# A mixer kernel on one core: the fill of the results' memory moves from SyncE's DMA queue to a later place in ScalarE's list

## The chip, the core and the metric

The kernel runs on one core of a Trainium2 chip. The metric is the device time of one execution in microseconds, the median of several. "Before" is the kernel as it stands, "the change" is the one edit described below. A profile is one profiled execution; its span runs from the first to the last instruction.

## The reference

For an input `x` of 8 x 256 tokens with 256 features, all float32:

```
xn = layernorm(x)
s  = attn(xn) + xn        h = layernorm(xn)*w + b;  Q,K,V = split(h @ W_in + b_in)
                          Q,K = rope(Q),rope(K);  A = sum over tokens of (K/|K|) * V
                          attn = (A * Q) @ W_out + b_out
g  = silu(moe(xn))        8 experts, each token goes to its best 2;
                          expert: (silu(x@Wg.T) * (x@Wu.T)) @ Wd.T, weighted and summed
out = x + s * g
```

The expert part is computed by the gathered rows only: every token is copied twice into a table sorted by expert, the table is worked through in blocks of 128 rows, and the results are gathered back.

## The kernel before, in words

The 2048 tokens are 16 tiles of 128 partitions x 256 features. Float32 products are made from float32r parts: each operand is split into a high and a low part, and three matmuls stand for one.

The program is written by hand, engine by engine; each engine works its own list in order and semaphores tie the lists together. There are three stages.

1. **Opening.** SyncE (SP) issues the loads of `x`, of weights and of constants. The norms are taken, the tokens turned, routing logits computed, and VectorE works out, for each token and each of its two experts, the slot in the sorted table (`slots`). Two tables lie in device memory: `rows` (39 blocks x 128 rows x 272 values, the sorted copies of the tokens) and `given` (39 x 128 x 256, the experts' results). Both are filled once with a constant before they are used: `rows` by an SP DMA at L348 (semaphore `s_zfill`), `given` by an SP DMA at L356 (`s_gfill`). The constant comes from the tile `zeros`, a view into `dT_l` (part of `parts_j`), which the block loop writes later.
2. **Scatter and attention side by side.** GpSimd (POOL) issues 32 indirect DMAs (`scatter`, L482), 16 for the tokens' first experts and then 16 for the second. Meanwhile TensorE, VectorE and ScalarE do the attention of the 8 batches: per batch `rotate`, `copy_right`, `norms` (ScalarE, L668 and L671), `products`, `mix`. SP loads the second expert's weights (`st_gu` at L374, `st_dn` at L391) and, once the first 16 scatters have landed (`s_scat_lo`), the first four blocks of the table (`early_load`, L381, DMA at L364). The splitting of the first two experts' weights on ScalarE is `high_part` (L682, L686); its parts for expert 1 wait for `s_stgu1`, the semaphore of L374.
3. **Blocks.** 39 jobs of 128 rows. A job on TensorE is: turn the rows (`turn`, L947), gate and up products (`half`, L974, 12 matmuls), turn the hidden values (L983), down product (`down`, L996, 12 matmuls). ScalarE takes `turned` (L676), `silu` (L731), `hidden` (L737), `result` (L742, the copy of the job's result that SP stores into `given` at L368). Jobs 0 to 3 take the early loads; job 4's rows are loaded only after SP has waited at L398 for all 32 scatters (`s_scat_hi`) and for `s_gfill`. After the last jobs POOL gathers the results from `given` (L573, L579), and VectorE and ScalarE finish the output.

ScalarE waits for `s_zfill` and `s_gfill` ahead of `turned(1, 1)`, since the jobs from there on overwrite the tile that the fills read. Its list between the third batch (`b == 2`) and the block loop is: `norms(2)`, `queries_out(3, 1)`, `high_part(0, 4)`, `high_part(0, 5)`, then `copy_right` and `norms` of batches 3 to 7, with `high_part(1, 0)` and `high_part(1, 1)` behind batch 6, `turned(0, 0)` ahead of `norms(7)`, and `high_part(1, 2)`, `high_part(1, 3)` behind it.

Of the kernel before, what the change touches and what calls it, by code (L numbers as in the profile page):

```python
# [7 lines left out]
P = 128  # L8
# [7 lines left out]
B, S, D = 8, 256, 256  # L16
# [8 lines left out]
JOBS = (TOPK * NT * P + E * (P - 1)) // P  # L25
# [44 lines left out]
C_COS = C_UPPER + P  # L70
# [22 lines left out]
def moe_mix_kernel(nc, x, small_w, w_in, b_in, w_out, b_out, w_gu, w_dn, consts, out):  # L93
    with ExitStack() as ctx:
        def sb(name, shape, dt=F32):
            return ctx.enter_context(nc.sbuf_tensor(name, shape, dt))
# [6 lines left out]
        given = nc.dram_tensor("given", [JOBS * P, D], F32, kind="Internal").ap()  # L103
# [20 lines left out]
        cst = sb("cst", [P, C_ALL])  # L124
# [127 lines left out]
        zeros = dT_l[:, 1, 0:3, :].rearrange("p a b -> p (a b)").bitcast(F32)[:, 0:ROW]  # L252
# [41 lines left out]
        def wait(eng, s, n):  # L294

            eng.wait_ge(s, n + CREDIT)

        def start_at_credit(eng, *sems):
            for s in sems:
                eng.sem_inc(s, CREDIT)  # L300
# [29 lines left out]
        @block.sync  # L330
        def _(sp):
            start_at_credit(sp, *s_xg, *s_yst)
            xch = x.rearrange("(t p) d -> p t d", p=P)

            def load_piece(n):
                tiles = slice(GROUPS[n].start, GROUPS[n].stop)
                sp.dma_start(xs[:, tiles, :], xch[:, tiles, :]).then_inc(s_x[n], 16)

            load_piece(0)
            load_piece(1)  # L340
            load_piece(2)
            sp.dma_start(win[:, :, :], w_in).then_inc(s_win, 16)
            load_piece(3)
            load_piece(4)
            sp.dma_start(cst[:, C_UPPER:C_ALL], consts[:, C_UPPER:C_ALL]).then_inc(s_cst, 16)
            sp.dma_start(st_gu[:, :, :], w_gu[:, 0, :, :]).then_inc(s_stgu0, 16)
            sp.wait_ge(s_zero, 1)
            sp.dma_start(rows.rearrange("(j p) d -> p j d", p=P),  # L348
                         zeros.rearrange("p (a d) -> p a d", a=1).broadcast_to([P, JOBS, ROW])
                         ).then_inc(s_zfill, 16)  # L350
            sp.dma_start(wout[:, :, :], w_out).then_inc(s_wout, 16)
            sp.dma_start(bout[:, :], b_out.broadcast_to([P, D])).then_inc(s_bout, 16)

            sp.wait_ge(s_hTp, B)
            sp.dma_start(st_dn, w_dn[:, 0, :, :]).then_inc(s_stdn0, 16)
            sp.dma_start(given.rearrange("(j p) d -> p j d", p=P),  # L356
                         zeros[:, 0:D].rearrange("p (a d) -> p a d", a=1).broadcast_to([P, JOBS, D])
                         ).then_inc(s_gfill, 16)


            def load(j, u):

                wait(sp, s_jx, j - 1)
                sp.dma_start(xg[:, u, :], rows[bass.ds(j * P, P), :]).then_inc(s_xg[u], 16)  # L364

            def store(j, u):
                wait(sp, s_yo, j + 1)
                sp.dma_start(given[bass.ds(j * P, P), :], yo[:, u, :]).then_inc(s_yst[u], 16)  # L368


            sp.wait_ge(s_first_lo, FIRST_GU)

            sp.sem_inc(s_ready, 1)
            sp.dma_start(st_gu[:, :, :], w_gu[:, 1, :, :]).then_inc(s_stgu1, 16)  # L374


            sp.sem_inc(s_all, 1)
            sp.wait_ge(s_jobs, 1)
            rows_needed = [sp.value_load(needed[0:1, j:j + 1], min_val=1, max_val=2) for j in range(AHEAD_LOADS)]
            for n in range(NT // SWAPS):  # L380
                sp.wait_ge(s_scat_lo[n], 16 * SWAPS)  # L381

            def early_load(j):
                sp.wait_ge(s_all, rows_needed[j])
                load(j, j % 2)

            for j in range(2):
                early_load(j)
            sp.wait_ge(s_first_lo, FIRST_PARTS)
            sp.sem_inc(s_ready_dn, 1)  # L390
            sp.dma_start(st_dn, w_dn[:, 1, :, :]).then_inc(s_stdn1, 16)  # L391
            for j in range(2, AHEAD_LOADS):
                early_load(j)
            sp.wait_ge(s_scat_hi, 16 * NT)
            sp.wait_ge(s_gfill, 16)

            def blocks(first, last):
                with sp.Fori(first, last) as i:  # L398
                    for u in range(2):
                        load(2 * i + u + 2, u)  # L400
                        store(2 * (i - 1) + u, u)


            blocks(1, XA_AFTER)
            for n in range(XA_PIECES):
                tiles = slice(4 * n, 4 * n + 4)
                sp.wait_ge(s_yTl, B)
                sp.dma_start(x_again[:, tiles, :], xch[:, tiles, :]).then_inc(s_xa, 16)
                blocks(XA_AFTER + n, XA_AFTER + n + 1)
            blocks(XA_AFTER + XA_PIECES, (JOBS - 3) // 2)  # L410
            load(JOBS - 1, (JOBS - 1) % 2)
            for j in range(JOBS - 5, JOBS):
                store(j, j % 2)

            outs = out.rearrange("(t p) d -> p t d", p=P)
            for n, tiles in enumerate(PIECES):
                sp.wait_ge(s_o, n + 1)
                sp.dma_start(outs[:, tiles, :], x_again[:, tiles, :]).then_inc(s_ost, 16)
            sp.wait_ge(s_ost, 16 * len(PIECES))
# [165 lines left out]
        def _(act):  # L585
# [70 lines left out]
            def copy_right(b):  # L656

                act.wait_ge(s_rot, b + 1)
                past(act, s_prod, b - 1)
                act.activation(kr[:, b % 2, :, :, QTR:P], by_half(k_bank(b)[:, :])[:, :, :, QTR:P],  # L660
                               ACT.Copy).then_inc(s_right, 1)
# [16 lines left out]
            def high_part(e, n):  # L678

                if n < FIRST_GU:  # L680
                    act.wait_ge((s_stgu0, s_stgu1)[e], 16)
                    ins = act.activation(gu_h[:, e, n // 2, (n % 2) * I:(n % 2 + 1) * I],  # L682
                                         st_gu[:, n // 2, (n % 2) * I:(n % 2 + 1) * I], ACT.Copy)
                else:
                    act.wait_ge((s_stdn0, s_stdn1)[e], 16)
                    ins = act.activation(dn_h[:, e, 2 * (n - FIRST_GU):2 * (n - FIRST_GU) + 2, :],  # L686
                                         st_dn[:, 2 * (n - FIRST_GU):2 * (n - FIRST_GU) + 2, :], ACT.Copy)
                ins.then_inc((s_first, s_second_hi)[e], 1)
# [15 lines left out]
            for b in range(1, B):  # L704
                copy_right(b)
                if b == B - 1:
                    turned(0, 0, bank[4])
                norms(b)
                if b == 1:
                    queries_out(2, 0)  # L710
                    queries_out(2, 1)
                    high_part(0, 2)
                    high_part(0, 3)
                    queries_out(3, 0)
                if b == 2:
                    queries_out(3, 1)
                    high_part(0, 4)
                    high_part(0, 5)
                if b >= B - 2:
                    for n in range(2):  # L720
                        high_part(1, 2 * (b - B + 2) + n)

            act.activation(unused[:, 3:4], ones[:, 0:1], ACT.Silu)
            act.wait_ge(s_zfill, 16)
            act.wait_ge(s_gfill, 16)
            turned(1, 1, bank[5])

            def silu(j, u):
# [10 lines left out]
            def result(j, u, round_):  # L739
                wait(act, s_down, j + 1)  # L740
                wait(act, s_yst[u], 16 * round_)
                act.activation(yo[:, u, :], bank[6][:, 0:D], ACT.Copy).then_inc(s_yo, 1)  # L742
# [10 lines left out]
            def mixed_high(b):  # L753
                act.wait_ge(s_qrot, b + 1)
                for k in range(KD):
                    ins = act.activation(hT_h[:, b, :, k, :],
                                         bank[5][:, k * S:(k + 1) * S].rearrange("p (u c) -> p u c", u=TPB),
                                         ACT.Copy, scale=amix[:, KD * b + k:KD * b + k + 1])
                ins.then_inc(s_yTh, 1)
# [8 lines left out]
            for j in range(2 * B):  # L768
                b, u = j // 2, j % 2
                hidden(j, u)  # L770
                if u == 0:
                    raw_queries(b)
                turned(j + 2, u, bank[7])
                silu(j + 1, 1 - u)
                if u == 1:
                    mixed_high(b)
                result(j, u, b)
            with act.Fori(B, (JOBS - 3) // 2) as i:
                for u in range(2):
                    j = 2 * i + u  # L780
# [680 lines left out]
```

## Time and profile before

| What | Value |
|---|---|
| Median of 3 runs | 287.51 us (285.9 to 288.93) |
| The profiled execution's own time | 287.39 us |
| Its span | 285.6 us |
| TensorE busy | 272.1 us, 95% of the span |
| POOL busy | 195.4 us, 68% |
| VectorE busy | 163.2 us, 57% |
| ScalarE busy | 134.0 us, 47% |
| Mean granted TensorE clock | 0.982 of full speed |
| DMA moved | 50.88 MB, mean 178 GB/s |

The profiled execution took 287.39 us, 0.12 us under the median, and its span is 1.79 us shorter than its time. TensorE is busy almost throughout, but its share says nothing of who waits in the first 90 us. The DMA line of the page shows the engines full in the slices up to about 50 us and half busy after that.

### The profile page before, as it was taken

What the parts mean: (1) busy time and instruction counts of PE and PEld (TensorE: products, weight loads), DVE (VectorE), ACT (ScalarE), POOL (GpSimd) and SP (SyncE); (2) the same over time, 40 slices, a digit from 0 to 9 for tenths busy, and PEclk for the clock granted to TensorE, in tenths of its full rate; (3) what the DMA queues carried; (4) which work ended last, traced back from release to release, by engine and by line L of the source; (5) the groups of instructions that cost most, each with busy time, mean ns of one, the idle gap of its engine ahead of it and who ended that gap; (6) DMA issues with size and microseconds to landing.
All of it is one profiled execution on the core that took longest, in us unless ns stands there. A gap on an engine that the chain in (4) does not pass through costs nothing.

```text
span 285.6 us, 6372 instructions
## 1 busy us (share of the span) xinstructions
PE 272.1 (95%) x1704; PEld 240.4 (84%) x1705; DVE 163.2 (57%) x406; ACT 134.0 (47%) x300; POOL 195.4 (68%) x175
## 2 busy tenths in 40 slices
PE   7789999998897999999999999999999999999993
PEld 7457978997785889898989898989898989888992
DVE  3597786697374676766676434343434333333886
ACT  3556856657643645555454434342424243433222
POOL 3879937777789699189698279539509706777760
PEclk9689999999899999999999999999999999999999
DMA  6999999366425626315517315744741114544574
GB/s 203 390 362 350 345 386 356 127 231 219 148 100 150 222 58 205 118 49 195 140 56 213 122 57 158 249 131 134 237 168 56 57 56 130 149 129 122 170 227 149
DMA packets 33938, 50.88 MB, mean 178 GB/s; under 512 B 3073, under 2 KB 29441, under 8 KB 32898
## 3 DMA queue, kind: packets, MB, share of 16 engines
q1 hardware_dynamic: 28832, 32.52, 34.8%
q0 software_dynamic: 4800, 18.09, 20.5%
q8 instruction: 6, 0.10, 0.1%
q10 hardware_dynamic: 290, 0.08, 0.1%
q14 instruction: 10, 0.08, 0.1%
HBM read 28.48 MB, written 22.21 MB: 177 GB/s over the span
## 4 chain that ended last, share of the span: by engine, by line
PE 56%; POOL 21%; issue 9%; DMA 6%; DVE 5%; ACT 1%; POOLq 1%; SPq 0%; DVEq 0%; ACTq 0%
PE bank L974 29%; PE bank L996 15%; POOL rows L482 10%; PE bank L983 4%; POOL xs L579 4%; POOL gu_h L573 3%; POOL gu_l L573 3%; PE bank L947 2%; DMA rows<-xn,slots_i 2%; PE bank L869 2%; DMA xs<-given,slots_i 1%; PE bank L847 1%; PE bank L823 1%; DMA xs<-in_x 1%; ACT work_j L592 1%
## 5 line engine op out<-in xcount | busy, mean ns | idle before, releaser
L974 PE MATMUL bank<-gu_h,parts_j 128*128 x312 | 101.6, 407 | 0.1
L974 PEld LDWEIGHTS bank<-gu_h,parts_j 128*128 128x128 f32 x312 | 56.2, 190 | 10.1 <-issue 0.3
L974 PE MATMUL bank<-gu_l,parts_j 128*128 x156 | 61.6, 395 | 0.0
L1315 DVE TENSOR_TENSOR parts_j<-bank,parts_j 128x512 fp32r<-128x512 f32 x39 | 27.0, 692 | 56.7 <-ACT parts_j L737 56.7
L996 PE MATMUL bank<-dn_h,parts_j 128*128 x312 | 56.9, 280 | 0.3 <-DVE parts_j L1315 0.3
L996 PEld LDWEIGHTS bank<-dn_h,parts_j 128*128 128x128 f32 x312 | 50.3, 188 | 3.5 <-issue 0.5
L742 ACT ACTIVATE work_j<-bank 128x256 f32<-128x256 f32 x39 | 15.0, 385 | 77.6 <-PE bank L996 77.6
L1309 DVE SCALAR_TENSOR_TENSOR work_j<-bank,wrow,work_j 128x512 f32<-128x512 f32 x39 | 29.2, 749 | 37.0 <-PE bank L974 37.0
L510 POOL TENSOR_TENSOR gu_h<-st_gu,ones 128x2048 fp32r<-128x2048 f32 x6 | 21.6, 3600 | 35.5 <-PE bank L996 35.5
L996 PE MATMUL bank<-dn_l,parts_j 128*128 x156 | 43.6, 280 | 0.0
L482 POOL DMA_INDIRECT rows<-xn,slots_i x32 | 32.0, 1001 | 13.5 <-issue 12.4
L974 PEld LDWEIGHTS bank<-gu_l,parts_j 128*128 128x128 f32 x156 | 29.7, 191 | 7.0
L731 ACT ACTIVATE work_j<-bank 128x512 f32<-128x512 f32 x39 | 23.4, 599 | 24.7 <-PE bank L974 24.7
L996 PEld LDWEIGHTS bank<-dn_l,parts_j 128*128 128x128 f32 x156 | 29.2, 187 | 0.0
L528 POOL TENSOR_TENSOR gu_l<-st_gu,gu_h 128x2048 fp32r<-128x2048 f32 x6 | 27.7, 4621 | 0.5
L737 ACT ACTIVATE parts_j<-bank 128x512 fp32r<-128x512 f32 x39 | 23.4, 599 | 2.5 <-issue 0.3
L983 PE MATMUL bank<-cst,work_j 128*128 128x128 f32 x156 | 23.4, 272 | 0.8 <-DVE work_j L1309 0.8
L892 PE MATMUL bank<-win_h,hT 128*128 128x256 f32 x128 | 23.6, 285 | 0.3 <-DVE work_a L1250 0.3
L892 PEld LDWEIGHTS bank<-win_h,hT 128*128 128x128 f32 x128 | 19.6, 188 | 0.6 <-DVE work_a L1250 0.5
L579 POOL DMA_INDIRECT xs<-given,slots_i x16 | 15.6, 972 | 4.9 <-issue 4.9
L983 PEld LDWEIGHTS bank<-cst,work_j 128*128 128x128 f32 x156 | 17.9, 139 | 0.8 <-issue 0.8
L892 PE MATMUL bank<-win_l,hT 128*128 128x256 f32 x64 | 17.9, 279 | 0.0
(170 smaller groups left out, 475.7 us busy)
## 6 DMA issues: line engine op xcount, KB each, us to landing
st_gu<-in_w_gu POOLq DMA_DIRECT2D x6, 1024.0 KB, 5.3
rows<-parts_j SPq DMA_DIRECT2D x1, 5304.0 KB, 27.4
xg<-rows SPq DMA_DIRECT2D x39, 136.0 KB
given<-parts_j SPq DMA_DIRECT2D x1, 4992.0 KB, 22.6
given<-work_j SPq DMA_DIRECT2D x39, 128.0 KB, 1.9
work_j<-in_w_dn POOLq DMA_DIRECT2D x6, 512.0 KB, 4.3
st_gu<-in_w_gu SPq DMA_DIRECT2D x2, 1024.0 KB, 9.0
work_a<-in_x SPq DMA_DIRECT2D x4, 512.0 KB, 4.4
```

Source lines behind the costliest of these rows:

```text
L482: pool.indirect_dma_start(rows, bass.IndirectOffsetOnAxis(slots_i[:, c, t:t + 1], axis=0), xn[:, t, :], None).then_inc(s_scat_hi if c else ...
L510: link(pool.tensor_tensor(out_, in_, one.broadcast_to(shape), ALU.mult))
L528: link(pool.tensor_tensor(lo[:, e % RW, :, :], staged, hi[:, e % RW, :, :].bitcast(F32), ALU.subtract))
L579: pool.indirect_dma_start(y_hi[t], None, given, bass.IndirectOffsetOnAxis(slots_i[:, 1, t:t + 1], axis=0)).then_inc(s_hi[t], 16)
L731: act.activation(sil[:, u, :], bank[u][:, :], ACT.Silu).then_inc(s_sil, 1)
L737: act.activation(dT_h[:, u, :, :], bank[4][:, :], ACT.Copy).then_inc(s_dTh, 1)
L892: ins = pe.matmul(o[:, u * D:(u + 1) * D], a[:, b, u, k, :], c[:, k, lo:hi], start=(k == 0 and m == 0), stop=(k == KD - 1 and m == 2))
L974: ins = pe.matmul(bank[2 * up + u][:, :], a[:, u, k, :], c, start=(n == 0), stop=(n == 3 * KD - 1))
L983: ins = pe.transpose(bank[4][:, c * P:(c + 1) * P], hid[:, u, c * P:(c + 1) * P], ident)
L996: ins = pe.matmul(bank[6][:, 0:D], a[:, u, c, :], b_, start=(n == 0), stop=(n == 3 * KI - 1))
L1309: dve.scalar_tensor_tensor(hid[:, u, :], bank[2 + u][:, :], wrow[:, u:u + 1], sil[:, u, :], ALU.mult, ALU.mult).then_inc(s_hid, 1)
L1315: dve.tensor_tensor(dT_l[:, u, :, :], bank[4][:, :], dT_h[:, u, :, :].bitcast(F32), ALU.subtract).then_inc(s_dT, 1)
```

## The change

The fill of `given` is taken off SP's list, where it stood ahead of the load of the second expert's weights. ScalarE issues it instead, on its own DMA queue, in the third batch's turn. The source is no longer `zeros` but 256 values of the constant tile `cst` (its cosine and sine tables), which nothing overwrites. (Every row of `given` is stored by a job before it is gathered, so the fill's value doesn't reach the output.) ScalarE's wait for `s_gfill` moves from ahead of `turned(1, 1)` to ahead of the first `result`. SP's wait for `s_gfill` at L398 stays.

```diff
@@ block.sync @@
             sp.wait_ge(s_hTp, B)
             sp.dma_start(st_dn, w_dn[:, 0, :, :]).then_inc(s_stdn0, 16)
-            sp.dma_start(given.rearrange("(j p) d -> p j d", p=P),
-                         zeros[:, 0:D].rearrange("p (a d) -> p a d", a=1).broadcast_to([P, JOBS, D])
-                         ).then_inc(s_gfill, 16)
@@ block.scalar @@
                 if b == 2:
                     queries_out(3, 1)
                     high_part(0, 4)
                     high_part(0, 5)
+                if b == 2:
+
+                    act.dma_start(given.rearrange("(j p) d -> p j d", p=P),
+                                  cst[:, C_COS:C_COS + D].rearrange("p (a d) -> p a d", a=1).broadcast_to([P, JOBS, D])
+                                  ).then_inc(s_gfill, 16)
                 if b >= B - 2:
...
             act.wait_ge(s_zfill, 16)
-            act.wait_ge(s_gfill, 16)
             turned(1, 1, bank[5])
...
                 if u == 1:
                     mixed_high(b)
+                if j == 0:
+                    act.wait_ge(s_gfill, 16)
                 result(j, u, b)
```

SP's list, from the load of the first expert's down weights on, before the change. Names are the tiles and tensors of the program; `st_gu<-in_w_gu` is the load of the second expert's weights.

```order
L355 DMA work_j<-in_w_dn 128x1024 [waits s_hTp]
L356 DMA given<-parts_j 128x39x256
L374 DMA st_gu<-in_w_gu 128x2048 [waits s_first_lo]
L379 TENSOR_LOAD needed [waits s_jobs]
L379 ISA x2
```

With the change the DMA at L356 is gone from it, and the load behind it stands directly behind the down weights.

ScalarE's list at the same place of the program as the new DMA, with the change (lines behind 356 are 5 lower in it, so L648 is `queries_out`, L681 `high_part`, L655 `copy_right`):

```order
50 L648 ACTIVATE xs<-bank 128x2x256 [waits s_xn,s_xn_act,s_qp]
51 L681 ACTIVATE dn_h<-work_j 128x512 [waits s_stdn0] x2
52 L716 DMA given<-cst 128x39x256
53 L655 ACTIVATE work_a<-bank 128x4x64 [waits s_prod,s_rot]
54 L663 ACTIVATE work_a,small<-work_a 128x256 [waits s_krec,s_rope,s_right]
```

The DMA stands behind the third batch's `queries_out` and two weight parts, with no wait of its own, and ahead of `copy_right(3)`.

ScalarE's list where the block loop begins, with the change (L730 is `silu`, L736 `hidden`, L741 `result`):

```order
78 L671 ACTIVATE parts_j<-bank 128x256 [waits s_up,s_jT,s_zfill]
79 L730 ACTIVATE work_j<-bank 128x512 [waits s_hid,s_gate]
80 L763 ACTIVATE small<-bank 128x16 [waits s_mix]
81 L681 ACTIVATE dn_h<-work_j 128x512 [waits s_stdn1] x2
82 L736 ACTIVATE parts_j<-bank 128x512 [waits s_down,s_hTq,s_amix]
83 L749 ACTIVATE bank<-xs 128x512 [waits s_jx]
84 L671 ACTIVATE parts_j<-bank 128x256 [waits s_up,s_jT]
85 L730 ACTIVATE work_j<-bank 128x512 [waits s_hid,s_gate]
86 L741 ACTIVATE work_j<-bank 128x256 [waits s_yst0,s_down,s_gfill]
```

Before, the wait for `s_gfill` was on the first of these rows; now it is on the last, `result(0, 0)`.

## Rows read from the trace of the kernel before

**Rows 1.** The chain that ended last: start us, us, what.

```profile
83.33 2.47 DMA rows<-xn,slots_i
...
86.17 2.15 DMA xg<-rows
```

**Rows 2.** Waits of PE, 64 to 90 us: total, times, longest.

```profile
PE bank L947 <- DMA xg<-rows: 2.0, 1, 2.0
```

**Rows 3.** SP in order of time: start us, us, line, operation.

```profile
6.20 0.65 SPq L348 DMA_DIRECT2D rows<-parts_j  x1
6.89 20.22 SPq L351 DMA_DIRECT2D work_a<-in_w_out  x1
...
28.14 0.46 SPq L356 DMA_DIRECT2D given<-parts_j  x1
55.71 0.33 SPq L374 DMA_DIRECT2D st_gu<-in_w_gu  x1
64.42 0.81 SPq L364 DMA_DIRECT2D xg<-rows  x2
```

**Rows 4.** The page's DMA issues: KB each, us from issue to landing.

```profile
rows<-parts_j SPq DMA_DIRECT2D x1, 5304.0 KB, 27.4
...
given<-parts_j SPq DMA_DIRECT2D x1, 4992.0 KB, 22.6
```

**Rows 5.** ScalarE in order of time, 54 to 82 us.

```profile
54.42 0.60 ACT L653 ACTIVATE xs<-bank 128x512 f32<-128x512 f32 x1 [2.48 <-PE bank L901]
54.92 1.14 ACT L686 ACTIVATE dn_h<-work_j 128x512 fp32r<-128x512 f32 x2
...
65.64 1.14 ACT L682 ACTIVATE gu_h<-st_gu 128x512 fp32r<-128x512 f32 x2
...
81.24 0.39 ACT L742 ACTIVATE work_j<-bank 128x256 f32<-128x256 f32 x1 [2.14 <-PE bank L996]
```

**Rows 6.** POOL's scatters (L482) issued between 41 and 46 us.

```profile
DMA to landing us min/median/max: 4.9/5.6/6.4
```

**Rows 7.** The same, issued between 51 and 54 us.

```profile
DMA to landing us min/median/max: 2.4/2.4/2.4
```

**Rows 8.** POOL in order of time.

```profile
41.47 1.24 POOL L482 DMA_INDIRECT rows<-xn,slots_i  x1 [3.88 <-issue]
...
61.56 0.96 POOL L482 DMA_INDIRECT rows<-xn,slots_i  x1 [0.30 <-issue]
```

**Rows 9.** PE in order of time.

```profile
68.28 0.42 PE L947 MATMUL bank<-cst,xg 128*128 128x128 f32 x2
```

**Rows 10.** Windows of 5 us: PE, PEld, DVE, ACT, POOL busy, granted clock, DMA share, GB/s.

```profile
30.00:35.00 5.00, 5.00 (x43) 5.00 (x43) 4.47 (x14) 4.66 (x9) 5.00 (x5) 1.00 1.07 338
35.00:40.00 5.00, 4.74 (x28) 3.82 (x27) 4.62 (x20) 3.46 (x10) 2.27 (x6) 1.00 1.08 386
...
55.00:60.00 5.00, 5.00 (x45) 5.00 (x44) 4.11 (x12) 4.05 (x15) 3.78 (x5) 1.00 0.76 245
60.00:65.00 5.00, 4.69 (x41) 4.49 (x40) 4.83 (x16) 2.51 (x10) 3.98 (x6) 1.00 0.40 149
65.00:70.00 5.00, 4.13 (x36) 3.89 (x35) 3.79 (x12) 3.37 (x11) 3.82 (x4) 1.00 0.81 267
70.00:75.00 5.00, 4.92 (x18) 3.83 (x17) 1.96 (x6) 3.66 (x8) 3.78 (x5) 0.66 0.43 146
75.00:80.00 5.00, 4.23 (x26) 3.66 (x25) 2.71 (x7) 3.21 (x7) 3.78 (x6) 1.00 0.41 139
```

**Rows 11.** The load at L374 (`st_gu`, 1024 KB).

```profile
DMA to landing us min/median/max: 5.2/5.2/5.2
```

**Rows 12.** VectorE in order of time, the slots of the first scatters.

```profile
39.41 0.18 DVE L1215 TENSOR_TENSOR slots_i<-slots_f 128x16 int32<-128x16 f32 x1
```

**Rows 13.** The chain that ended last, where the gathers begin.

```profile
234.03 1.72 DMA given<-work_j
...
236.61 1.04 POOL gu_h L573
```

## Prediction
> **What bounds the kernel now.** I read the chain of waits first, then PE's waits, then the lists of SP, ScalarE and POOL around the two places that the edit touches, and last the windows of 5 us for the DMA engines. The chain shows which delay would reach the end. From 88 us on it is TensorE at one job after the other. Ahead of that it is not TensorE: the 32 scatters follow each other on POOL from 41.47 to 83.33, 1.35 us apart [rows 8, 1], the last and lands 2.47 us later, then SP loads job 4's rows, from 86.17 for 2.15 us, to 88.32 [rows 1]. PE waits 2.0 us for that load [rows 2]. So there is a cover: whatever delays jobs 0 to 3 by less than 2.0 us costs nothing, and each us beyond costs one; and whatever delays the last scatter or job 4's load costs one for one.
>
> The fill is now issued on SP at 28.14 [rows 3] and takes 22.6 us to land, for 4992 KB [rows 4], thus until 50.7. In that stretch the DMA engines are full: a share of 1.07 to 1.08 at 338 and 386 GB/s [rows 10]. Nobody is seen to wait for it. ScalarE needs it behind its weight parts of 65.64 [rows 5] and SP behind the last scatter of 83.33 [rows 1], both long after 50.7. From 55 to 80 us the engines move 245, 149, 267, 146 and 139 GB/s [rows 10], about half of what they can. On this view the new place looks free. The question is who shares that stretch and how late it is.
>
> **The change part by part.**
>
> *What is taken away.* SP loses one DMA of 0.46 us at 28.14; its next work is at 55.71 and waited for VectorE, not for SP [rows 3]. The loads ahead of it in the queue are not moved. The scatters issued from 41 to 46 us, beside the fill, take 4.9 to 6.4 us to land, those from 51 to 54 us 2.4 [rows 6, 7]. Without the fill the first ones land 3 us earlier, and nothing waits for them: POOL only needs the first 16 after it has issued all of them, and it goes on at its own pace in both stretches. The worth of the removal is bounded by POOL's start: its slots are ready at 39.59 [rows 12], its first scatter starts at 41.47 with 1.24 us [rows 8], a delay of 1.88 us. The nearest other first indirect DMA, the first gather, starts 0.86 us after what released it (236.61 less 234.03 and 1.72, [rows 13]), when the engines are not full. So the gain lies between 0 and 1.0 us. I take 0, as the gap may as well be POOL's own work before it starts.
>
> *What ScalarE pays to issue it.* 0.46 us by SP's row of the same DMA [rows 3]. ScalarE has waited 2.48 us for PE just before, and does its two weight parts from 54.92 to 56.06 [rows 5]. Cost 0 on the path, at most 0.46. The fill starts between 54.4 and 56.1; I take 55.5.
>
> *The moved wait.* It stood where the fill had been over for at least 15 us (65.64 less 50.7). Now it stands ahead of `result(0, 0)`, which ran at 81.24 [rows 5]. Behind it on ScalarE are `hidden(1)` and all that follows, so PE would stop within a job. When does the fill land? It brings 5.11 MB. The other traffic from 55 to 80 us is 5 us times (245 + 149 + 267 + 146 + 139), which is 4.73 MB [rows 10]. Together 9.84 MB; at 386 GB/s that takes 25.5 us, at 338 29.1 us [rows 10], and the scatters after 80 us add some 0.3 MB, 1 us. That gives 82 to 85.6. With `result(0, 0)` itself later (next term, 81.24 + 4.5 = 85.7) the wait is just covered. I take 0 for this term; the upper end is in the rivals.
>
> *Who shares the engines with it.* This is the term I cost. The last of the first 16 scatters is issued at 61.56 [rows 8]; SP's first early load goes out at 64.42 [rows 3], so it landed at about 64.2. Beside a fill such a scatter takes 5.6 us (4.9 to 6.4) in place of 2.4 [rows 6, 7]: it lands at 67.2, and the load of job 0's rows goes out at 67.4. That load took 2.15 us without a fill [rows 1]. With it no row shows one; bounds are 2.15 and 2.15 plus the scatters' largest excess, 4.0. I take the median excess of 3.2, since it has the same row size and number, and get 5.35: it lands at 72.7. PE turned these rows at 68.28 [rows 9]. So job 0 begins 4.5 us later. The cover of 2.0 us for job 4 takes its part [rows 2], and 4.5 - 2.0 = 2.5; PE's own order then follows job by job. The lower end (4.9 and 2.15) gives a landing at 68.8, delay 0.5, cost 0. The upper end (6.4 and 6.15) gives 74.3, delay 6.0, cost 4.0.
>
> The Trainium skill, page "DMA: Bandwidth & Descriptors", section "Issuing engines are not separate DMA queues", says that DMAs from ScalarE, SyncE and GpSimd run on the same 16 engines and interleave. This case's trace agrees: a scatter on POOL's queue took 5.6 us beside a fill on SP's queue, 2.4 without [rows 6, 7]. Were the new queue a way of its own, the sum would be 0.
>
> *The load of the second expert's weights* took 5.2 us from 55.71 [rows 11, 3], landing at 60.9; ScalarE uses it at 65.64 [rows 5]. With the same excess of 3.2 it lands at 64.1, with 4.0 at 64.9: covered, by 0.7 us at least.
>
> **The sum.** 0 + 0 + 0 + 2.5 = +2.5 us on the profiled execution's 287.39 (span 285.6 and 1.79 around it), thus **289.9 us**. That execution is 0.12 us under the median of the runs, 287.51, so against the median it is +2.4, or 0.8%. A measurement of this kernel tells about 1% from no change (2.9 us).
>
> **The rivals.**
>
> *A. SP is held behind ScalarE's fill (slower).* Mechanism: the descriptors of the two queues are made in one place, and the large fill holds it. For: on SP, the small DMA issued 0.04 us after the first large fill (5304 KB, 6.20) was held for 20.22 us, until 27.11 [rows 3], 6.5 us before that fill landed at 33.6 [rows 4]. Against: that is one queue behind itself; no row has a large DMA on one of the two queues and a small one on the other. Price: a fill of 4992 KB holds SP from 55.5 for 16.1 us (22.6 less 6.5) to 19.7 us (20.9 by the sizes), thus to 71.6 to 75.2. If SP's weight load at 55.71 has slipped in ahead, the rows of job 0 go out at 71.6 rather than 67.4, and land 2.15 later at 73.8 at the earliest: delay 5.5, cost 3.5. If the weight load comes behind, it lands at 76.8 (71.6 + 5.2), and ScalarE's list, in which it is used at 65.64 ahead of `turned(0, 0)`, is 11 us late: cost 9. It decides from the point where SP's next DMA is issued over 2 us late. The middle of the two is +6, **293.6 us**.
> The Trainium skill, page "Perfetto Trace Analysis", section "DMA Instruction — HWDGE (DVE, Sync)", has this rule: the block that generates descriptors is shared by two sequencers and locked by one until all of its descriptors are generated. By that rule the time is this rival's; the trace bears out only the hold within one queue.
>
> *B. The fill outlives its cover (slower).* If the engines give the mixed small rows only 320 GB/s, under the 338 of the row, the same 9.84 MB take 30.8 us and the landing is at 87 to 88, after `result(0, 0)` at 85.7, and the last scatter and job 4's load run beside the fill as well. For: the sum above ends within 1 us of the need. Price: 2.3 us of ScalarE's wait on top of 2.5, or 3.2 for the last scatter in place of it: +5, **292.4 us**.
>
> *C. All hidden (no change).* The scatters' 4.9 to 6.4 us stand in a stretch in which SP's queue had a backlog; in the new place the engines have air between the scatters, those from 51 on took 2.4. If the excess is under 1 us for each of the two steps, the 1.7 us between the load's landing (66.6) and the turn (68.28) and the 2.0 us cover it: **287.5 us**.
>
> *D. POOL starts earlier (faster).* With empty engines at 40 us the first scatter starts up to 1.0 us earlier and the whole chain of scatters with it, if nothing is lost behind: **286.5 us**. For: a gap of 1.88 us. Against: later scatters keep their pace in full stretches. No mechanism that I see gives over 1%.
>
> **How the numbers follow.** Chances: forecast 0.38, A 0.25, B 0.12, C 0.16, D 0.09. The likeliest gives 289.9. The range goes from D's 286.5 to 294.5, which holds the lower half of A and leaves out its case of a late weight load (0.12) and a part of D (0.04). Slower by over 1% (above 290.4): a third of the forecast's spread (0.13), A 0.22, nearly all of B (0.09), in sum 0.44. Faster by over 1% (below 284.6): 0.05, for what I don't see. Within 1%: 0.51.
>
> **What would show it.** The forecast: the scatters issued from 56 to 62 us land after 5 to 6 us; SP's first load goes out at about 67.4; PE's first turn is at 72 to 73; PE's 2.0 us wait for job 4's rows is gone; `result(0, 0)` is not released by the fill. A: SP's DMA at 55.7 or its first load lasts many us in SP's list, and ScalarE waits for the weight load. B: ScalarE's `result` waits for the DMA of `given`. C: the first turn stays at 68 to 69. D: the first scatter starts before 41. The prediction is wrong if the fill lands well before 80, or if the small loads don't feel it.

## The result, and the profile after

| | Before | The change |
|---|---|---|
| Median | 287.56 us (4 runs, 285.9 to 288.93) | 291.32 us (4 runs, 290.28 to 292.67) |
| Profiled execution, its span | 287.39, 285.6 us | 292.05, 290.2 us |
| Mean granted TensorE clock | 0.982 | 0.970 |

The ratio is 1.0119, with a 95% interval of 1.0076 to 1.0162: slower by 3.4 us in the ratio, 3.8 us between the medians, 4.6 us between the two profiled spans. The forecast was 289.9 with a range of 286.5 to 294.5, so the time lies in the range; the sum was 1.4 us short. (The ratio is the one on record, with its interval; here and below it is not the quotient of the two medians, which comes out up to 0.6% apart, as for tail8.)

SP of the change in order of time (start us, us, line, operation, count):

```profile
55.98 0.33 SPq L369 DMA_DIRECT2D st_gu<-in_w_gu  x1
68.59 1.64 SPq L359 DMA_DIRECT2D xg<-rows  x2
70.34 1.16 SPq L386 DMA_DIRECT2D work_j<-in_w_dn  x1
```

The first early load goes out at 68.59, not at 64.42 [rows 3]. The weight load in front of it, issued 1.3 us after ScalarE's fill, took its usual 0.33 us to issue: the fill on the other queue doesn't hold it.

ScalarE of the change: the new DMA, two waits that it brings about (for the weight load, and for the first turn of rows), and the first result:

```profile
54.69 0.43 ACTq L716 DMA_DIRECT2D given<-cst  x1
...
67.07 1.15 ACT L677 ACTIVATE gu_h<-st_gu 128x512 fp32r<-128x512 f32 x2 [1.06 <-DMA st_gu<-in_w_gu]
...
75.82 0.38 ACT L671 ACTIVATE parts_j<-bank 128x256 fp32r<-128x256 f32 x1 [6.64 <-PE bank L948]
...
88.57 0.38 ACT L741 ACTIVATE work_j<-bank 128x256 f32<-128x256 f32 x1 [2.24 <-PE bank L997]
```

PE of the change, the first turn of rows and the first matmuls of job 0; the last row is job 4's turn:

```profile
75.12 0.66 PE L948 MATMUL bank<-cst,xg 128*128 128x128 f32 x2 [5.49 <-issue]
...
76.99 1.22 PE L975 MATMUL bank<-gu_h,parts_j 128*128 x2 [0.56 <-issue]
...
93.59 0.38 PE L948 MATMUL bank<-cst,xg 128*128 128x128 f32 x2
```

TensorE stands for 5.49 us ahead of its first turn, which comes at 75.12 in place of 68.28 [rows 9], 0.13 us behind the landing of its rows (68.59 and 6.4). The chain that ended last goes through this gap, and from it along TensorE's own list to job 4 and beyond:

```profile
69.64 5.49 issue
75.12 0.66 PE bank L948 x2
```

In front of job 4's turn it no longer waits: the cover of 2.0 us [rows 2] is used up. The page's DMA issues, and two landing times (issue to landing of the load of job 0's rows, issued at 68.59, and of the last first-pick scatter, the sixteenth and last for the tokens' first experts, issued at 61.22):

```profile
given<-cst ACTq DMA_DIRECT2D x1, 4992.0 KB, 27.7
```

```profile
DMA to landing us min/median/max: 6.4/6.4/6.4
...
DMA to landing us min/median/max: 7.2/7.2/7.2
```

The fill lands at 82.4 (54.69 and 27.7), 6 us ahead of the first result at 88.57, so the moved wait costs nothing. The load takes 6.4 us where a free one took 2.15 [rows 1].

The windows of the change: PE, PEld, DVE, ACT, POOL busy, granted clock, DMA share, GB/s.

```profile
35.00:40.00 5.00, 4.78 (x30) 3.90 (x29) 4.65 (x19) 3.20 (x10) 2.53 (x7) 1.00 0.01 4
...
60.00:65.00 5.00, 4.69 (x41) 4.49 (x39) 4.83 (x16) 2.28 (x8) 2.37 (x4) 1.00 1.01 347
65.00:70.00 5.00, 3.84 (x33) 3.67 (x31) 2.88 (x10) 2.48 (x8) 3.18 (x4) 1.00 1.07 388
70.00:75.00 5.00, 0.00 (x0) 0.00 (x0) 0.70 (x2) 0.00 (x0) 3.84 (x4) 0.62 1.07 381
75.00:80.00 5.00, 4.31 (x15) 3.57 (x15) 1.97 (x6) 4.02 (x10) 3.78 (x5) 0.50 1.05 382
80.00:85.00 5.00, 4.24 (x22) 3.59 (x21) 1.44 (x4) 2.92 (x7) 3.78 (x6) 0.85 0.67 237
```

Against [rows 10] the picture is turned round: the engines are idle from 35 to 40 us, where the fill was, and full from 60 to 80, where they were half busy. The granted clock is at half (1.2 GHz) from about 71.3 to 81.5, behind TensorE's idle time, against 70.5 to 74 before.

A second path shows in POOL's list, and the prediction had not seen it:

```profile
40.90 1.24 POOL L477 DMA_INDIRECT rows<-xn,slots_i  x1 [3.06 <-DVE slots_i L1217]
...
55.42 1.29 POOL L477 DMA_INDIRECT rows<-xn,slots_i  x1 [0.30 <-issue]
...
65.64 0.22 POOL L485 TENSOR_SCALAR xn<-wts 128x4 f32<-128x4 f32 x1 [2.84 <-DMA rows<-xn,slots_i]
...
85.76 0.96 POOL L477 DMA_INDIRECT rows<-xn,slots_i  x1 [0.30 <-issue]
```

POOL begins its scatters 1.23 us behind its slots, not 2.06 us. Then, ahead of the second picks, it swaps the weights of three groups of tiles, and the third swap waits for the landing of the twelfth scatter (issued at 55.42, landed 10.1 us later, 5.3 before). POOL stands for 2.84 us and its last scatter goes out at 85.76, not at 83.33 [rows 1].

### The profile page after: what moved, and what is told of

It reads as the page before. It is cut to its first block, busy times and chain, and to the rows that moved or that the text cites. A ratio compares the mean times of both kernels' runs of the same rounds, so it can differ in the third digit from the quotient of the medians.

```text
span 290.2 us, 6371 instructions
## 1 busy us (share of the span) xinstructions
PE 273.5 (94%) x1704; PEld 242.1 (83%) x1705; DVE 163.2 (56%) x406; ACT 133.9 (46%) x300; POOL 196.1 (68%) x175
## 4 chain that ended last, share of the span: by engine, by line
PE 68%; POOL 10%; issue 8%; DVE 6%; DMA 3%; ACT 3%; POOLq 1%; DVEq 0%; SPq 0%; ACTq 0%
PE bank L975 32%; PE bank L997 16%; PE bank L984 5%; POOL xs L574 4%; PE bank L893 4%; PE bank L902 3%; PE bank L948 3%; POOL gu_h L568 3%; POOL gu_l L568 3%; PE bank L870 2%; PE bank L848 1%; DMA xs<-given,slots_i 1%; PE bank L824 1%; DMA xs<-in_x 1%; ACT work_j L587 1%
## 5 line engine op out<-in xcount | busy, mean ns | idle before, releaser
L741 ACT ACTIVATE work_j<-bank 128x256 f32<-128x256 f32 x39 | 15.0, 384 | 77.8 <-PE bank L997 77.8
L730 ACT ACTIVATE work_j<-bank 128x512 f32<-128x512 f32 x39 | 23.4, 599 | 23.7 <-PE bank L975 23.7
L523 POOL TENSOR_TENSOR gu_l<-st_gu,gu_h 128x2048 fp32r<-128x2048 f32 x6 | 27.7, 4623 | 0.5
L736 ACT ACTIVATE parts_j<-bank 128x512 fp32r<-128x512 f32 x39 | 23.3, 598 | 2.5 <-issue 0.2
L948 PE MATMUL bank<-cst,xg 128*128 128x128 f32 x78 | 15.4, 280 | 5.5 <-issue 5.5
## 6 DMA issues: line engine op xcount, KB each, us to landing
given<-cst ACTq DMA_DIRECT2D x1, 4992.0 KB, 27.7
```

Of the source, the lines that this page charges most:

```text
L523: link(pool.tensor_tensor(lo[:, e % RW, :, :], staged, hi[:, e % RW, :, :].bitcast(F32), ALU.subtract))
L730: act.activation(sil[:, u, :], bank[u][:, :], ACT.Silu).then_inc(s_sil, 1)
L736: act.activation(dT_h[:, u, :, :], bank[4][:, :], ACT.Copy).then_inc(s_dTh, 1)
L948: ins = pe.transpose(o[:, k * P:(k + 1) * P], xg[:, u, k * P:(k + 1) * P], ident)
```

## How the executions are compared

The opening of an execution varies by up to 1.6 us, and its later part by another 1.3: from the third expert's weights to the eighth's (POOL, L510 in before, first and last of six) every profiled execution of any kernel took either 116.01 or 114.73 us. The medians mix both, so the place of a loss is read from times relative to the moment at which VectorE begins the first slots (39.41 in [rows 12]). Three of them are in the table: POOL's last scatter, TensorE's first turn, and job 4's turn, from which on the kernel is one job after the other. Each row rests on one profiled execution, and its median on 4 to 12 executions (two for sp_late).

| Kernel | Last scatter | First turn | Job 4's turn | Median, and before's beside it | Ratio (95%) |
|---|---|---|---|---|---|
| before | +43.92 | +28.87 | +49.03 | 287.56 | |
| the change | +46.09 | +35.45 | +53.92 | 291.32, 287.56 | 1.0119 (1.0076 to 1.0162) |
| act_early | +43.91 | +28.88 | +48.92 | 287.48, 287.5 | 1.0017 (0.9977 to 1.0057) |
| half | +45.49 | +31.60 | +50.53 | 288.7, 287.5 | 1.006 (1.0019 to 1.01) |
| tail8 | +46.47 | +30.25 | +51.56 | 291.11, 287.5 | 1.0184 (1.0135 to 1.0234) |
| warm | +46.08 | +36.60 | +53.05 | 290.5, 287.5 | 1.0144 (1.0086 to 1.0201) |
| lazy | +43.17 | +34.35 | +53.21 | 289.7, 287.1 | 1.006 (1.0013 to 1.0107) |
| tail8_lazy | +43.02 | +30.00 | +47.99 | 284.75, 287.1 | 0.9885 (0.9788 to 0.9982) |
| b4 | +43.31 | +34.75 | +52.98 | 290.95, 287.1 | 1.0111 (1.0072 to 1.0149) |
| sp_late | +43.28 | +43.42 | +62.49 | 299.23, 287.1 | 1.0374 (1.0267 to 1.0481) |
| before_lazy | +43.76 | +28.87 | +48.82 | 287.55, 287.79 | 0.9974 (0.995 to 0.9999) |
| before_tail8 | +43.30 | +28.88 | +48.33 | 286.6, 287.79 | 0.9953 (0.992 to 0.9986) |
| lazy_warm | +43.18 | +34.48 | +54.91 | 289.69, 287.79 | 1.0066 (1.0033 to 1.01) |
| tail8_lazy2 | +43.15 | +30.00 | +48.19 | 286.14, 287.79 | 0.9949 (0.992 to 0.9979) |

For the change the sum closes in the trace: job 4's turn is 4.89 us later. The first turn is 6.58 later, 2.03 of it are covered by the wait for job 4's rows that is gone, and the jobs in between took 0.34 longer. Of the 4.89 us, 4.6 are left between the ends of the two profiled spans and 3.8 between the medians; where the rest goes is not shown.

## The experiments

### act_early: the same queue, the old time

```diff
             turned_high(7)
+            act.wait_ge(s_cst, 16)
+            act.dma_start(given ..., cst[:, C_COS:C_COS + D] ...).then_inc(s_gfill, 16)
             logits_out(2)
...
-                if b == 2:
-                    act.dma_start(given ..., cst[:, C_COS:C_COS + D] ...).then_inc(s_gfill, 16)
```

> The fill stays on ScalarE's queue, from the same constant tile and with the wait ahead of the first result, but is issued at about 27 us, when SyncE issued it before. Theory 1 (the rows of the early scatters and loads are late since the fill runs beside them): the stretch from 55 us on is free again, so the first turn of rows is back at 68.3 and the time at before's 287.5, ratio 1.00 (286.5 to 288.5). Theory 2 (ScalarE's queue, its issue or the moved wait costs): the time stays near the change's 291.3, ratio 1.012.

Measured: ratio 1.0017, first turn and job 4's turn within 0.11 us of before's. (The fill was issued at 24.64, earlier than the expectation had it.) Neither ScalarE's queue, nor its 0.43 us to issue, nor the constant tile, nor the moved wait costs anything by itself. The whole loss hangs on when the fill runs.

### half: half the fill

```diff
-                    act.dma_start(given.rearrange("(j p) d -> p j d", p=P), ... [P, JOBS, D])
+                    act.dma_start(given.rearrange("(j p) d -> p j d", p=P)[:, 19:JOBS, :], ... [P, JOBS - 19, D])
```

> The change with the fill cut to the last 20 of 39 blocks, 2560 KB (the rest of the memory is left unfilled; every row that is gathered is stored by a job). Theory 1: the fill is over at about 69 rather than 82.4. The last first-pick scatter at 61.2 is still beside it and lands near 67 to 68.5; the load of job 0's rows, issued behind it, meets the fill's last part or none and takes 2.2 to 3.5 in place of 6.4. The first turn is at 70.5 to 72, of which 2.0 are covered: the time is 288 to 289.5, ratio 1.003 to 1.007. Theory 2: no dependence on the size, 291.3.

Measured: 288.7, the number that theory 1 has. The last first-pick scatter, issued at 61.41, still took 6.7 us, but the early load behind it took 3.2, not 6.4, and the first turn is 3.85 us earlier than in the change (+31.60 against +35.45). But the chain that ended last no longer comes from the first turn. It comes from POOL's last scatter, by way of the load of job 4's rows:

```profile
85.53 2.47 DMA rows<-xn,slots_i
...
88.37 2.08 DMA xg<-rows
...
90.57 0.43 PE bank L948 x2
```

By TensorE's own list job 4's turn would have come about 0.3 us earlier (its last matmuls before it start at 89.83, and the turn follows such matmuls after 0.44 us where it doesn't wait). POOL waited 2.4 us for its twelfth scatter here too, so the time of half is theory 1's by its number and rests on both delays.

### tail8: a fifth of the fill

The same edit with `[:, 31:JOBS, :]` and `[P, JOBS - 31, D]`.

> The change with the fill cut to the last 8 of 39 blocks, 1024 KB, all else as in the change (the other blocks are left unfilled). Theory 1: the fill is over by about 61, the early loads are clean, and POOL starts its scatters at 40.9 as in the change, 0.6 us ahead of before. The time is 286.5 to 287.5, ratio 0.996 to 1.00. Theory 2 (queue, issue or wait on ScalarE): 291.3.

Theory 1 had the first turn nearly right (+30.25, before +28.87) and the time wrong: with a fifth of the bytes the kernel is no faster than with all of them. POOL's waits in it, from 38 to 100 us (total, times, longest):

```profile
POOL xn L485 <- DMA rows<-xn,slots_i: 3.2, 1, 3.2
```

The chain of tail8 that ended last has the same step, and leads from it to job 4:

```profile
54.23 10.45 DMA rows<-xn,slots_i
...
84.94 2.47 DMA rows<-xn,slots_i
...
87.78 2.12 DMA xg<-rows
89.91 0.12 issue
90.03 0.68 PE bank L948 x2
90.71 3.96 PE bank L975 x12
```

The small fill, the weight load behind it (9.7 us to land, 5.2 before [rows 11]) and the scatters meet in the same few us, and the twelfth scatter takes 10.4 us. POOL waits for it, every later scatter is late, and job 4's rows with them. Behind the 2.43 us of idle time that this gives TensorE, twelve matmuls take 3.96 us, where they take 2.76 in the next job: the granted clock was 0.50 from 90 to 92 us. So there are two paths: P, which is theory 1's (job 0's rows late, TensorE late), and Q (the twelfth scatter late, POOL late). In the change Q ends 0.7 us ahead of P: job 4's rows are there at 92.9 (the load of 90.87 took 2.0 us), and TensorE comes to them at 93.59 without a wait. (The expectations below put that at 93.2, where the turn of the job before begins.) Even these 0.7 us were close by chance: the last scatter took 4.7 us to land there and 2.5 in the run named warm, whose job 4's rows came 2 us before they were used.

### lazy and tail8_lazy: path Q removed

```diff
-            for n in range(NT // SWAPS - 1):
-                second_weights(n)
             for t in range(NT):
-                if t == NT - SWAPS:
-                    second_weights(NT // SWAPS - 1)
+                if t % SWAPS == 0:
+                    second_weights(t // SWAPS)
                 scatter(1, t)
```

lazy is the change with this edit, tail8_lazy is tail8 with it.

> The change, with POOL's second picks in another order: the weights of a group of four tiles are swapped (which waits for the landing of that group's first scatters) just ahead of that group's second scatters, not for three groups ahead of all. It takes away POOL's wait of 2.84 us for the twelfth scatter, which lands after 10.1 us in the change. Theory P (the loss is the late rows of job 0: late last first-pick scatter and slow early load): the scatters end 2.8 us earlier, yet the first turn stays at about 75 and the time at 290.5 to 291.3. Theory Q (the loss is POOL's wait, which makes job 4's rows late): the time falls by 2.5 to 3, to 288.5. If both paths end within 0.3 us of each other, as the change's trace has it (job 4's rows at 92.9, TensorE free at 93.2), P's number comes out.

> The change with the fill cut to the last 8 blocks (1024 KB) and with POOL's weight swaps ahead of each group, as in the run named lazy. With the small fill the first turn was at 68.7, no later than before, and POOL still waited 3.2 us, so path Q stands alone. Theory Q: without that wait the time is back at or below before's, 286.5 to 288. Rival (another cost on ScalarE's queue, or noise between programs): it stays at 290 to 291, as the run named tail8.

Measured for tail8_lazy: 0.9885 (four runs), and 0.9949 when it was run again with twelve, as tail8_lazy2. POOL has no wait for a landing in it, its scatters end 3.45 us earlier than in tail8 (+43.02 against +46.47), job 4's turn 3.57 earlier. One edit on POOL takes tail8 from 1.0184 to under before, and the same edit on before does next to nothing (before_lazy, 0.9974): that Q made tail8 slow is shown.

Measured for lazy: 289.7, ratio 1.006; the intervals of lazy and of the change overlap. In its trace job 4's turn is 0.71 us earlier than the change's (+53.21 against +53.92), though POOL's last scatter is 2.9 us earlier. By the medians that is between the two expectations, by the trace it is P's: P alone is left and costs 4.2 of the 4.9 us at job 4's turn. The first turn itself came 1.1 us earlier than in the change (+34.35), which neither theory had.

### b4: the fill two batches later

```diff
-                if b == 2:
+                if b == 4:
```

> The change with the fill issued in the fifth batch's turn (about 59.5) rather than the third's (54.7). The load of the second expert's weights (55.9 to 61) and the twelfth scatter are then clear of the fill for the most part. Theory Q: POOL's wait for the twelfth scatter is gone or under 0.5 us. Theory P: the last first-pick scatter (61.2) and the early loads still run beside the fill and the first turn is at 73 to 75; the fill lands at about 86 to 87, just ahead of the first result. So P alone is left: the time is 290 to 292. If the moved wait bites (the fill lands later than 88.5), 292 to 295.

Measured: 290.95, P alone. The weight load took 5.4 us, POOL did not wait for a landing, the last first-pick scatter took 6.6 us, the first early load 6.3. That scatter and the next (issued at 60.44 and 62.80, 6.6 and 6.8 us) ran beside the fill with the weight load already landed, at 60.6: the fill is enough to slow them. The fill, issued at 58.5, landed 25.3 us later, ahead of the first result. Q without P (tail8), P without Q (b4, lazy): each alone costs 2.5 to 4.2 us at job 4's turn, both together 4.9. They overlap and do not add.

### sp_late: the same time, the old queue

```diff
             sp.dma_start(st_gu[:, :, :], w_gu[:, 1, :, :]).then_inc(s_stgu1, 16)
+            sp.dma_start(given ..., cst[:, C_COS:C_COS + D] ...).then_inc(s_gfill, 16)
```

The fill on ScalarE is taken out.

> The change with the fill issued by SyncE, directly behind the load of the second expert's weights (56 us), on SyncE's own queue. If a large fill holds its queue's next DMA, as the first fill held one for 20 us, the early loads, issued at 64.4 before, go out no earlier than 70 to 75 and land behind the whole fill, after 78; the first turn is 10 us or more later than before's 68.3 and the time is 296 to 302. If only the sharing of the engines counts and not the queue, it is the change's 291.

Measured: 1.0374, two runs. SP in order of time:

```profile
55.11 0.44 SPq L370 DMA_DIRECT2D given<-cst  x1
66.58 8.82 SPq L359 DMA_DIRECT2D xg<-rows  x2
75.51 1.22 SPq L389 DMA_DIRECT2D work_j<-in_w_dn  x1
```

The two early loads take 8.82 us to issue (0.81 in [rows 3], 1.64 in the change), the first of them 1.26 and the second 7.47. The first turn is at 81.86, 15.3 us behind the first load's issue and just behind the fill's landing at 81.5 (55.11 and 26.4). So a large fill holds what stands behind it in its own queue, in part at the issue and in part behind it. At this late place ScalarE's queue is worth 8 us against SP's (299.2 against 291.3); before, at the early place, SP's next DMA came only after the fill had landed.

### warm and lazy_warm: the half clock

```diff
+            keep_warm(bank[4][:, 0:P], 30)
             turn(0, 0, 0, bank[4])
```

lazy_warm is lazy with 14 in place of 30.

> The change with 30 small matmuls on ones (128 x 128) on TensorE ahead of the first turn of rows, so that it works through most of the 5.5 us in which it waits for the load. Theory 3 (part of the loss is the half clock that TensorE is granted from 71.6 to 81.4 behind its idle time): the clock stays at full speed, the first two jobs take about 2 us less in sum, and the time falls to about 289.5 and the mean clock rises. Theory 1 alone (the wait is the loss, and the half clock of the opening was there before too, from 70.8 to 73.5): at most 1 us less, 290.3 to 291.3. If the 30 matmuls run past the landing of the load, the turn is late and the time is above the change's.

> The run named lazy (the change, POOL's swaps ahead of each group) with 14 small matmuls on TensorE ahead of the first turn of rows. In lazy TensorE waits 4.4 us for job 0's rows and the granted clock is half for some 10 us from 70 us on. Theory: with POOL's path out of the way the half clock is on the path, and without it the first jobs take 1 to 1.5 us less: the time falls from 289.7 to 288.3 to 288.8. If the half clock cost nothing, 289.7.

Measured for warm: the windows, columns as above.

```profile
70.00:75.00 5.00, 5.00 (x47) 1.00 1.07 363
75.00:80.00 5.00, 4.13 (x26) 1.00 1.04 393
```

The clock stays at full, and from the first to job 4's turn it takes 16.45 us in place of the change's 18.47: the half clock costs 2.0 us of that stretch. But the matmuls ran 1.15 us past the moment of the turn (+36.60), so 0.87 us are left (+53.05), and the median, 290.5, cannot be told from the change's: theory 3 was right on the clock and missed on the time (289.5). Before paid for a shorter stretch of half clock as well, under its 2.0 us of cover.

Measured for lazy_warm: 289.69, as lazy. The expectation missed. The 14 matmuls end at 71.9, the turn waits another 1.30 us, and in the profiled execution the half clock only came later, in two pieces (76 to 79 and 82 to 86). Its chain goes through the load of job 2's rows, still beside the fill:

```profile
74.65 7.44 DMA xg<-rows
82.09 0.12 issue
82.21 0.51 PE bank L946 x2
```

So a second small load on TensorE's path was slow there, and the run doesn't show what the clock alone is worth. Whether a number between 14 and 30 would have gained is open.

### before_lazy and before_tail8: the order and the size at the old place

> The kernel before with one edit: POOL swaps a group's weights just ahead of that group's second scatters (as in the run named lazy). In the kernel before POOL never waited for a landing there, so nothing should go: theory P and Q both say 287 to 287.5, ratio 0.998 to 1.002. If the order of POOL's work is worth something by itself, 286 to 286.5. It tells how much of the gain of the run named tail8_lazy (0.9885) comes from the order alone.

> The kernel before with the fill cut to the last 8 blocks (1024 KB), at its old place on SyncE's queue. The DMA engines are then idle from about 37 us to the first scatter, and nothing is added behind. If idle engines let POOL start its scatters earlier (1.1 us behind its slots in the change, 1.9 before), the chain of scatters ends 0.6 to 0.8 us earlier and the time is 286.5 to 287, ratio 0.997 to 0.998. If the early start is worth nothing, 1.00.

> The run named tail8_lazy again, with more rounds, beside the two kernels of before's placing. If both the order on POOL and the small late fill are what made 0.9885, it stays under 0.995 here; if that number was the luck of four runs, it lies at 0.997 to 1.00, as before_tail8.

Measured: before_lazy 0.9974, a gain of at most 0.5% by its interval; before_tail8 0.9953; tail8_lazy2 0.9949. tail8_lazy2 is the kernel of tail8_lazy again, so more than half of the gain in 0.9885 was the luck of four runs, and it cannot be told from before_tail8. In before_tail8 POOL begins 1.24 us behind its slots, as in every kernel whose DMA engines are idle there (1.23 to 1.24 in all eleven of them), against 2.06, 2.07 and 2.13 in the three with the full fill at the early place. Its last scatter and job 4's turn are 0.6 and 0.7 us earlier. So the change's own gain is real, 0.8 us at POOL's start. If nothing is put in the way behind it, it is worth 0.7 us at job 4's turn; the ratio of before_tail8 has 0.5%, with 0.1 to 0.8% in its interval. Both faster versions fill 8 blocks of 39, wherever they do it; the late place brings nothing more. They rest on this: a row of `given` that is gathered has been stored by a job, so the other 31 blocks need no value.

## Why the prediction came out as it did

**The cover of 2.0 us, the kind of path:** right. The loss is the first turn's delay less the wait for job 4's rows, 6.58 less 2.03 in the trace. At job 4's turn that makes 4.9 us where the sum had 2.5, a miss of 2.4; the medians show only 1.4 of that miss, and since nothing here accounts for the rest, that the forecast came so close is luck.

**The term "who shares the engines with it":** the right mechanism, undersized, and the step that the missing us come from. The prediction took the last first-pick scatter at 5.6 us; it was 7.2. It took the early load at 5.35; it was 6.4. It put the load's issue at 67.4 and it was 68.59. A first turn 4.5 us later was forecast, 6.58 measured (6.84 on the clock of the span). The stated upper end, 6.0, was short as well.

The rows behind the 5.6 us were taken in the last 9 us of a fill. Scatters issued in before at 41 to 46 us, then at 46.8 to 49.5; the fill lands at 50.7:

```profile
DMA to landing us min/median/max: 4.9/5.6/6.4
...
DMA to landing us min/median/max: 2.8/3.5/3.7
```

Scatters issued in the change at 66.3 to 72.8 us, then at 74.0 to 80.4; the fill lands at 82.4:

```profile
DMA to landing us min/median/max: 6.6/7.2/7.6
...
DMA to landing us min/median/max: 3.4/4.6/6.5
```

Toward the end of either fill the landings get short, and the prediction's rows come from there, while the scatter and the load that count ran in the middle of the new one. The weight load beside them adds little: b4, where it had landed, has 6.6 and 6.3 us in place of 7.2 and 6.4. Why a fill slows others less toward its end is not shown.

**What is taken away:** the gain at POOL's start was bounded by 0 and 1.0 us and taken as 0. It was 0.83 us (2.06 to 1.23), shown again by before_tail8 (2.06 to 1.24).

**"POOL only needs the first 16 after it has issued all of them":** this step failed. POOL does need them there, for the weight swaps, and the twelfth held it for 2.84 us. In the change that path ended 0.7 us ahead of the other, so it cost the total little, which is luck; alone it costs 2.5 us (tail8). The prediction did not ask who waits for the first scatters between their issue and the second picks.

**The load of the second expert's weights:** said to be covered by 0.7 us at least. It landed after 11.1 us, not 8.4 to 9.2, at 67.1, and ScalarE waited 1.06 us. It was hidden, since the wait for job 0's rows came behind it on the same engine.

**The moved wait and B:** the fill landed at 82.4, inside the 82 to 85.6 of the sum, and the first result had moved to 88.6. Right, with 6 us to spare.

**Rival A:** refuted as it was put. SP's DMA at 55.98, 1.3 us behind the start of ScalarE's fill, issued in 0.33 us. A queue is held behind its own large fill (sp_late, 8.82 us), not behind the other's. In the full stretch some of SP's issues did take 1.2 us in place of 0.4. The prediction's price, a hold of 16 to 20 us, is ruled out. The Trainium skill, page "Perfetto Trace Analysis", section "DMA Instruction — HWDGE (DVE, Sync)", has the block locked until all descriptors are generated; no run here shows such a lock between the two queues, though a shorter one than the 1.3 us between the two issues would not show either. The Trainium skill, page "DMA: Bandwidth & Descriptors", section "Issuing engines are not separate DMA queues", says that DMAs from the three engines interleave on the same 16 DMA engines. The trace agrees: beside ScalarE's fill POOL's scatters took 6.6 to 7.6 us and SP's load 6.4, against 2.4 and 2.15 without.

**C and D:** C did not happen; D's mechanism did, and was given back. The half clock behind TensorE's idle time, 2.0 us over the first jobs, was in no term. Before had a piece of it too, and the jobs between the first turn and job 4 lengthened by only 0.34 us.

**Open:** why the twelfth scatter of all takes 10 us while the thirteenth, issued later, takes 7 to 8. The runs narrow it down. It took 9.6 to 10.4 us wherever the fill and the weight load started within 1.3 us of each other on two queues (the change, half, tail8, warm, lazy, lazy_warm, tail8_lazy2). It took 6.5 with the fill 3.3 us behind the weight load (b4), 7.1 with the whole fill directly behind it on the same queue (sp_late), and 5.3 with no fill. What sets the two paces of the block loop is open as well.

## What to carry to other kernels

A stretch in which the DMA engines are half busy is not free room for a large transfer: look at which small, waited-for transfers run in it, and price each by a row from the middle of a transfer of the same kind, not from its last few us, and beside as many large transfers as there will be. A large fill belongs where the engines are full and nobody waits, even if the profile looks ugly there. Where a delay has two paths, a smaller fill that removes only one of them (tail8) shows the other; and a number that comes out as expected (half) doesn't tell by which of the two.

## What the runs showed of the hardware

- A small load or scatter of 136 KB took mostly 2.0 to 2.8 us to land with no large transfer beside it, 6.6 to 7.6 in the middle of a fill, and from 6.5 down to 2.8 in the fill's last 9 us. One scatter took 9.6 to 10.4 where a fill and a 1 MB load started together from two queues.
- Behind a fill of 4992 KB in the same queue two small loads took 8.82 us to issue and the rows of the first were used 15.3 us after its issue (sp_late). On the other queue a DMA issued 1.3 us behind the fill took 0.33 us to issue, later ones up to 1.2. Both queues ran on the same DMA engines at 347 to 388 GB/s.
- POOL's first indirect DMA began 1.23 us behind its slots with idle DMA engines and 2.06 to 2.13 with full ones.
- The loop of the jobs ran at one of two paces in all 14 profiled executions, 116.01 or 114.73 us for the same work, with the granted clock at 1.00 from 100 to 280 us in before, the change and tail8_lazy.
